# Layer 0's experts: the third bias enters as a product ahead of the gate's scaling, and the lower halves are shared by two engines

## What was changed

The third bias is no longer added after the scaling. `b3 / gate` enters the bank of the third product ahead of the scaling by `gate`: rows of `1 / gate` (upper and lower parts, zero where the expert isn't chosen) are turned together with the gates, and one matmul of 40 rows with a selector that holds `b3` opens the accumulation. With the scaling, an expert that isn't chosen then gives zero, so the sign, the mask and the masked addition are dropped. Of the 16 lower halves of the hidden rows the even ones stay on GpSimd and the odd ones go to VectorE. Two filler matmuls per step go. The selectors grow from 7 to 10 units, and each now takes a cast and a subtraction on GpSimd.

```diff
@@ -86,7 +86,8 @@
 ALL_UNITS = sum(N_UNITS.values())
 STAGED, RING = 6, 12
 
-SELECT = layout(("one8", 8 * P), ("pair8", 4 * P), ("pair16", 8 * P))
+SELECT = layout(("one8", 8 * P), ("pair8", 4 * P), ("pair16", 8 * P), ("b3", E0 * P))
+BIAS_ROWS = 5 * E0
 SELECT_UNITS = -(-SELECT["cols"] // UNIT)
 
 
@@ -160,6 +161,7 @@
         lrec = sb("lrec", [P, NT])
         gates = sb("gates", [P, NT, E3])
         gate_mask = sb("gate_mask", [P, NT, E3])
+        lifted = sb("lifted", [P, NT, E0])
         n_routed = {0: E0 + 8 - K0, 1: E1 + 8 - K1, 2: E2 + 8 - K2, 3: E3 + 8 - K3}
         routed = {i: sb(f"routed{i}", [P, NT, n]) for i, n in n_routed.items()}
         taken = sb("taken", [P, NT, max(n_routed.values())])
...
@@ -226,11 +226,11 @@
         stage = sb("stage", [P, STAGED, UNIT])
         wh = sb("wh", [P, RING, UNIT], F32R)
         wl = sb("wl", [P, RING, UNIT], F32R)
-        select = sb("select", [2 * E3, SELECT_UNITS * UNIT], F32R)
+        select = sb("select", [BIAS_ROWS, SELECT_UNITS * UNIT], F32R)
         xnh, xnl = (sb(n, [P, B, CH], F32R) for n in ("xnh", "xnl"))
         hidh, hidl = (sb(n, [P, 3, CH], F32R) for n in ("hidh", "hidl"))
-        gates2 = sb("gates2", [P, NT, 2 * E3], F32R)
-        gateT = sb("gateT", [2 * E3, B, CH], F32R)
+        gates2 = sb("gates2", [P, NT, BIAS_ROWS], F32R)
+        gateT = sb("gateT", [BIAS_ROWS, B, CH], F32R)
         b2h, b2l = (sb(n, [2 * E3, P], F32R) for n in ("b2h", "b2l"))
 
         def f32(ap):
@@ -336,6 +336,7 @@
         LAST_OF_GROUP = {i: {g: n for n, g in enumerate(GROUP[i]) if g is not None} for i in range(4)}
         EXPERTS = {0: E0, 1: E1, 2: E2, 3: E3}
         GATES = {0: E0, 1: E1, 2: E2 + 1, 3: E3}
+        TURNED_ROWS = {i: BIAS_ROWS if i == 0 else 2 * GATES[i] for i in range(4)}
         ROUTER = {i: w("ffn", f"gate{i}") for i in range(4)}
         F_BASE = [{n: 0 for n in F}]
         for i in range(3):
@@ -418,7 +419,11 @@
 
                 for u in range(SELECT_UNITS):
                     pool.wait_ge(staged[u % STAGED], 16 * (u // STAGED + 1))
-                    nc.gpsimd.tensor_copy(select[:, u * UNIT:(u + 1) * UNIT], stage[0:2 * E3, u % STAGED, :]).then_inc(unstaged, 1)
+                    pool.wait_ge(unstaged, u)
+                    nc.gpsimd.tensor_copy(select[:, u * UNIT:(u + 1) * UNIT], stage[0:BIAS_ROWS, u % STAGED, :]).then_inc(pool_step, 1)
+                    pool.wait_ge(pool_step, u + 1)
+                    lo = select[4 * E0:BIAS_ROWS, u * UNIT:(u + 1) * UNIT]
+                    nc.gpsimd.tensor_tensor(lo, stage[4 * E0:BIAS_ROWS, u % STAGED, :], f32(lo), ALU.subtract).then_inc(unstaged, 1)
                 pool.wait_ge(unstaged, SELECT_UNITS)
                 pool.sem_inc(select_ready, 1)
 
...
@@ -452,6 +457,8 @@
                 def rest(n):
 
                     pool.wait_ge(X["hh"], n + 1)
+                    if n >= 1:
+                        pool.wait_ge(X["hl"], n)
                     if n >= 3:
                         pool.wait_ge(X["x2"], n - 2)
                     nc.gpsimd.tensor_tensor(hidl[:, n % 3, :], hid[:, n % 3, :], f32(hidh[:, n % 3, :]), ALU.subtract).then_inc(X["hl"], 1)
@@ -469,7 +476,7 @@
                         pool.sem_inc(x_ready, 1)
 
                 for n in range(N + 2):
-                    if n < N:
+                    if n < N and n % 2 == 0:
                         rest(n)
                     if n >= 2:
                         add(n - 2)
@@ -534,7 +541,7 @@
                         pe.wait_ge(s["v"], 1)
                     if i == 1 and j == 2:
 
-                        pe.wait_ge(X["xm"], len(E0_STEPS))
+                        pe.wait_ge(X["y"], len(E0_STEPS))
                     if j >= 4:
 
                         pe.wait_ge(s["vblk"], j - 3)
...
@@ -783,7 +790,7 @@
                         pe.wait_ge(F["gT"], by_chunk(0, c))
                     if n >= 1:
 
-                        pe.wait_ge(X["mk"], n)
+                        pe.wait_ge(X["on"], n)
                     mm(bank(5), selector("one8", e, 2 * E0), gateT[0:2 * E0, c, :], start=True, stop=True).then_inc(X["bc"], 1)
 
                 def hidden(n):
@@ -794,13 +801,14 @@
                         pe.wait_ge(X["x3"], n - 1)
                     pe.wait_ge(unit_ready, U0 + e + 1)
                     product(bank(n % 2), U0 + e, 0, xnh[:, c, :], xnl[:, c, :], None).then_inc(X["p1"], 1)
-                    product(bank(3 + n % 2), U0 + e, 1, xnh[:, c, :], xnl[:, c, :], None).then_inc(X["p3"], 1)
+                    mm(bank(3 + n % 2), selector("b3", e, BIAS_ROWS), gateT[:, c, :], start=True, stop=False)
+                    product(bank(3 + n % 2), U0 + e, 1, xnh[:, c, :], xnl[:, c, :], None, start=False).then_inc(X["p3"], 1)
 
                 def out(n):
                     e, c = E0_STEPS[n]
                     pe.wait_ge(X["hh"], n + 1)
                     if n >= 1:
-                        pe.wait_ge(X["xm"], n)
+                        pe.wait_ge(X["y"], n)
                     product(bank(2), U0 + e, 2, hidh[:, n % 3, :], hidl[:, n % 3, :], (X["hl"], n + 1)).then_inc(X["x2"], 1)
 
 
@@ -813,8 +821,6 @@
                         turn_gates(0, 1)
                     if n == E0 + 4:
                         keep_busy(8, 7)
-                    elif n > E0:
-                        keep_busy(2, 7)
                     if n + 2 < N:
                         gate(n + 2)
                         hidden(n + 2)
@@ -1142,9 +1148,6 @@
 
                         act.wait_ge(X["x3"], n - 1)
                     nc.scalar.activation(gate_on[:, n % 2, :], bank(5), ACT.Copy).then_inc(X["on"], 1)
-                    if n >= 4:
-                        act.wait_ge(X["xm"], n - 3)
-                    nc.scalar.activation(mk[:, n % 4, :], bank(5), ACT.Sign).then_inc(X["mk"], 1)
 
                 def hidden(n):
                     b1 = w("ffn", "b1_0", E0_STEPS[n][0], E0_STEPS[n][0] + 1)
@@ -1490,7 +1493,10 @@
                 total, inverse, most = some(lsum, c), some(lrec, c), some(lmax, c)
                 if i == 0:
 
-                    own(v_.scalar_tensor_tensor(gt_, some(routed[0], c, E), 1e-30, mask, ALU.max, ALU.mult))
+                    own(v_.tensor_scalar(lg, some(routed[0], c, E), 1e-30, None, ALU.max))
+                    v_.tensor_tensor(gt_, lg, mask, ALU.mult)
+                    own(v_.reciprocal(lg, lg))
+                    own(v_.tensor_tensor(some(lifted, c), lg, mask, ALU.mult))
                 elif i == 2:
 
                     own(v_.tensor_scalar(most, some(top8, c)[:, :, 8 - K2], 1e-8, float(np.float32(1.0 - 1e-8)), ALU.max, ALU.min))
@@ -1511,7 +1517,14 @@
                 G = GATES[i]
                 upper = some(gates2, c, G)
                 own(v_.tensor_copy(upper, some(gates, c, G)))
-                v_.tensor_tensor(some(gates2, c)[:, :, G:2 * G], some(gates, c, G), f32(upper), ALU.subtract).then_inc(F["gates"], 1)
+                ins = v_.tensor_tensor(some(gates2, c)[:, :, G:2 * G], some(gates, c, G), f32(upper), ALU.subtract)
+                if i == 0:
+
+                    inverse, upper = some(lifted, c), some(gates2, c)[:, :, 2 * G:3 * G]
+                    own(v_.tensor_copy(upper, inverse))
+                    v_.tensor_copy(some(gates2, c)[:, :, 4 * G:5 * G], inverse)
+                    ins = v_.tensor_tensor(some(gates2, c)[:, :, 3 * G:4 * G], inverse, f32(upper), ALU.subtract)
+                ins.then_inc(F["gates"], 1)
 
             def router(i, c, part=None):
 
...
@@ -1606,20 +1619,22 @@
                         dve.wait_ge(X["y"], n - 3)
                     v_.tensor_tensor(x3[:, n % 4, :], bank(3 + n % 2), gate_on[:, n % 2, :], ALU.mult).then_inc(X["x3"], 1)
 
+                def rest(n):
+
+                    dve.wait_ge(X["hh"], n + 1)
+                    dve.wait_ge(X["hl"], n)
+                    if n >= 3:
+                        dve.wait_ge(X["x2"], n - 2)
+                    v_.tensor_tensor(hidl[:, n % 3, :], hid[:, n % 3, :], f32(hidh[:, n % 3, :]), ALU.subtract).then_inc(X["hl"], 1)
+
                 def multiply(n):
                     e, c = E0_STEPS[n]
-                    dve.wait_ge(X["mk"], n + 1)
                     dve.wait_ge(X["x2"], n + 1)
-                    if n >= 2:
-                        dve.wait_ge(X["y"], n - 1)
-                    v_.scalar_tensor_tensor(x2m[:, n % 2, :], bank(2), w("ffn", "b2_0", e, e + 1), mk[:, n % 4, :],
-                                            ALU.add, ALU.mult).then_inc(X["xm"], 1)
-                    dve.wait_ge(X["xm"], n + 1)
                     dve.wait_ge(X["x3"], n + 1)
                     if n >= 2:
 
                         dve.wait_ge(X["ya"], n - 1)
-                    v_.scalar_tensor_tensor(ye[:, n % 2, :], x3[:, n % 4, :], w("ffn", "b3_0", e, e + 1), x2m[:, n % 2, :],
+                    v_.scalar_tensor_tensor(ye[:, n % 2, :], bank(2), w("ffn", "b2_0", e, e + 1), x3[:, n % 4, :],
```

(16 more changed lines are left out.)

## The program it belongs to

```python
def _L0_ffn_ref(x, gate_w, w1, b1, w2, b2, w3, b3, sw1, sw2, sw3):   # x: 1024 tokens x 128
    ...
    scores = jax.nn.softmax(logits.astype(jnp.float32), axis=-1)
    top_vals, idx = jax.lax.top_k(scores, K)                          # K = 2 of E = 8
    weights = jnp.take_along_axis(scores, idx, axis=1).astype(x.dtype) * ROUTE_SCALE
    xs = xt[:, None, :] * weights[:, :, None]
    for e in range(E):
        mask = (idx == e).astype(x.dtype)
        h = jax.nn.silu(jnp.einsum('tkd,hd->tkh', xs, w1[e]) + b1[e])
        x2 = jnp.einsum('tkh,dh->tkd', h, w2[e]) + b2[e]
        x3 = jnp.einsum('tkd,hd->tkh', xs, w3[e]) + b3[e]
        y = y + jnp.sum(x2 * x3 * mask[:, :, None], axis=1)
    z = jax.nn.silu(xt @ sw1.T) * (xt @ sw2.T) @ sw3.T
    return (y + z).reshape(B, S, D)
```

## The kernel as it stood

| | |
|---|---|
| three runs | 559.96, 558.61, 556.02 us; median 558.61 |
| the profiled execution | 554.48 us, span 552.5 us |
| TensorE, matmul | busy 503.2 us (91%) |
| VectorE | busy 388.8 us (70%) |
| ScalarE | busy 281.2 us (51%) |
| GpSimd | busy 150.9 us (27%) |
| chain that ended last | PE 61%, DVE 17%, ACT 12%, issue 5%, POOL 4% |

### Its profile

How to read it: one execution, slowest core, us unless ns; L and a number is a source line. 1 busy time by engine, 2 the same in 40 slices (tenths; PEclk the granted TensorE clock), 3 DMA queues, 4 the chain that set the end, 5 groups by cost and what they waited for, 6 DMA issues and landing times.

```text
span 552.5 us, 6698 instructions
## 1 busy us (share of the span) xinstructions
PE 503.2 (91%) x2125; PEld 316.1 (57%) x2125; DVE 388.8 (70%) x810; ACT 281.2 (51%) x472; POOL 150.9 (27%) x154
## 2 busy tenths in 40 slices
PE   5789889989988979999899999999988999889996
PEld 2467755556446746665656677777733333345663
DVE  1878447999877668656458988888853654668875
ACT  4054525775814544561164455555465868755442
POOL 1498500577776000430000038404700000000000
PEclk9999999999959999999799999999988999999999
DMA  8422100000025000110000002201000000000000
GB/s 310 185 58 59 30 1 1 1 0 1 0 81 173 15 1 1 43 44 1 0 1 1 1 30 87 57 1 30 15 0 0 1 1 1 0 1 1 1 19 19
DMA packets 9827, 17.53 MB, mean 32 GB/s; under 512 B 1217, under 2 KB 8641, under 8 KB 9538
## 3 DMA queue, kind: packets, MB, share of 16 engines
q1 hardware_dynamic: 9794, 17.12, 9.5%
HBM read 16.59 MB, written 0.52 MB: 31 GB/s over the span
## 4 chain that ended last, share of the span: by engine, by line
PE 61%; DVE 17%; ACT 12%; issue 5%; POOL 4%; DMA 1%; DVEq 0%; SPq 0%; POOLq 0%; PEldq 0%; ACTq 0%
PE ps L660 11%; PE ps L664 10%; PE ps L661 10%; PE ps L591 3%; PE ps L511 3%; PE ps L726 3%; PE ps L516 3%; PE ps L900 2%; DVE arena L1586 2%; ACT arena L1233 1%; ACT arena L1234 1%; ACT arena L1235 1%; PE ps L949 1%; POOL arena L445 1%; PE ps L564 1%
## 5 line engine op out<-in xcount | busy, mean ns | idle before, releaser
L1130 ACT ACTIVATE hidh<-arena 128x512 fp32r<-128x512 f32 x82 | 51.8, 632 | 76.4 <-DVE arena L1586 74.2
L660 PE MATMUL ps<-xnh,wh 128*128 128x512 f32 x196 | 83.5, 426 | 3.9 <-DVE arena L1577 2.3
L664 PE MATMUL ps<-xnl,wh 128*128 128x512 f32 x196 | 77.6, 396 | 0.0
L661 PE MATMUL ps<-xnh,wl 128*128 128x512 f32 x196 | 77.1, 393 | 0.0
L432 POOL CAST wh<-stage 128x384 fp32r<-128x384 f32 x49 | 25.5, 521 | 176.1 <-PE ps L664 167.3
L1586 DVE TENSOR_TENSOR arena<-ps,arena 128x512 f32<-128x512 f32 x72 | 49.5, 687 | 22.0 <-PE ps L726 21.8
L1545 DVE TENSOR_TENSOR hidl<-arena,hidh 128x512 fp32r<-128x512 f32 x82 | 58.9, 718 | 7.0 <-ACT hidh L1130 2.2
L434 POOL TENSOR_TENSOR wl<-stage,wh 128x384 fp32r<-128x384 f32 x49 | 59.2, 1207 | 3.9
L660 PEld LDWEIGHTS ps<-xnh,wh 128*128 128x128 f32 x196 | 37.1, 189 | 19.1 <-issue 10.7
L660 PE MATMUL ps<-hidh,wh 128*128 128x512 f32 x98 | 43.8, 447 | 4.6 <-ACT hidh L1130 2.5
L1123 ACT ACTIVATE arena<-ps 128x512 f32<-128x512 f32 x64 | 38.1, 599 | 17.6 <-PE ps L664 16.7
(11 more groups left out here) (248 smaller groups left out, 895.4 us busy)
## 6 DMA issues: line engine op xcount, KB each, us to landing
stage<-in_units SPq DMA_DIRECT2D x56, 192.0 KB, 2.4
w_heads<-in_heads SPq DMA_DIRECT2D x1, 1676.0 KB, 8.6
w_heads<-in_dft SPq DMA_DIRECT2D x1, 1280.0 KB, 5.8
w_a<-in_a SPq DMA_DIRECT2D x1, 580.0 KB, 8.9
xT<-in_x SPq DMA_DIRECT2D x1, 512.0 KB, 3.6
out<-xT SPq DMA_DIRECT2D x2, 256.0 KB, 2.0
w_a<-in_a SPq DMA_DIRECT2D x1, 411.5 KB, 5.0
w_base<-in_base SPq DMA_DIRECT2D x1, 336.0 KB, 4.0
```

Of the source, the lines that this page charges most:

```text
L660: mm(o, unit_part(wh, u, n), hi, start=start, stop=False)
L661: mm(o, unit_part(wl, u, n), hi, start=False, stop=False)
L664: return mm(o, unit_part(wh, u, n), lo, start=False, stop=stop)
L1130: nc.scalar.activation(hidh[:, m % 3, :], hid[:, m % 3, :], ACT.Copy).then_inc(s["hh"], 1)
```

## On the chip

The edit cost 1.2% of the run time.

| | kernel before | changed kernel |
|---|---|---|
| median of 20 executions | 557.21 us | 560.80 us |
| ratio to the kernel before | 1 | 1.0115, 95% interval 1.0072 to 1.0157 |
| the profiled execution, span | 554.48 us, 552.5 us | 563.10 us, 561.3 us |

The change makes the kernel a little slower: by the ratio 0.0115 x 557.2 = 6.4 us, between 4.0 and 8.7. The disturbed executions, among them one of the changed kernel of 960.77 us, are left out of the ratio but not of the medians, which is why these lie closer together.

What follows compares the result with a forecast made beforehand. The prediction took TensorE (54.02 of 57 us busy) and VectorE (52.20) to share the limit of layer 0's expert loop. Sum: 558.6 - 4.5 (loop) + 5.5 (start) = 559.6 us, range 553 to 565.

Steps and rivals of the forecast that it cites:

- no change over 1%: Whole kernel: time within 1% of the kernel before, chance 0.58; faster by over 1% 0.2, slower by over 1% 0.22.
- The start, +5.5 us: Start of attention: ten selector casts and subtractions on GpSimd end near 29.9 us, 6.2 us late; 5.5 us reach the end.
- VectorE's relief: Expert loop of layer 0: without masked bias additions and with the last product reading PSUM, VectorE drops to some 42 to 45 us.
- The prediction's own terms, 52.20 - 19 + 10 to 13: VectorE in the loop: 52.20 us busy, 19 freed; back come lower halves, 6 to 9, and router operations, 4.
- The extra router operations: Second chunk in the expert loop: six more small router operations on VectorE, each up to 1272 ns, put at 4 us.
- The loop, -4.5 us: Expert loop of layer 0: TensorE becomes the sole limit, only its waits can shrink; 4.5 us off, hardly over 8.
- a net gain of 1 us of work: TensorE in the expert loop: 16 bias products come, 12 fillers go, at 0.26 us each, adding 1 us net.

## Review

### Why the prediction was right in its total and wrong in the loop

The forecast was 559.6 us, in the range 553 to 565, with no change over 1% as the likeliest case. The measured 560.8 us lies within; the ratio of 1.0115 is just past that 1%, on the slower side. Part of the closeness is the base: the sum started from 558.6 us, the median of three runs, where that of twenty is 557.2. The prediction had both signs of the sum as +5.5 us for the start and -4.5 us for the expert loop of layer 0. The first held, the second didn't.

**Main cause of the slowdown.** There are two. The first: ten subtractions on selector units, put on GpSimd's queue ahead of attention. They move attention's first subtraction from 23.75 to 29.93 us and the first gate product of the expert loop from 94.06 to 100.53 us. The kernel before with only this new start had its loop at 100.48 us, unchanged inside at 60.59 us, and measured a ratio of 1.0119; the changed kernel with only these subtractions gone started its loop at 94.41 us and measured 1.0033 instead of 1.0115 (0.9981 to 1.0086 against 1.0072 to 1.0157). The second: the bias product costs the loop 7.2 us (63.82 us with it, 56.60 without), more than the 4.0 us that all the rest of the change gained there (from 60.59). With both taken back, that is without the subtractions and with the bias product stretched by zero rows from 40 to 128, the loop started at 93.81 us, took 57.92 and the ratio was 0.9946 (0.9903 to 0.9989).

**The start, +5.5 us: right in its mechanism, of the right order in its size.** It priced a selector unit by a weight unit of 1.76 us, though it touches few partitions, and had the ten end near 29.9 us; the trace shows 29.93. It then took "most of this", 5.5 us, to the end. At the start of the expert loop all of it was still there, 6.47 us. How much reached the end is less sure: the ratio of 1.0119 for the new start alone means 6.6 us with an interval from 1.2 to 12, and the estimate at equal clocks below means about 4.

**VectorE's relief: right.** The masked addition gone, the last product down from 1185 to 745 ns now that it reads PSUM, and VectorE at some 42 to 45 us: it is busy 44.87 us in the whole loop of 63.82. (The prediction's own terms, 52.20 - 19 + 10 to 13, add up to 43.2 to 46.2.) The Trainium skill says in "GPSIMD Engine Reference", Specifications, that GpSimd shares its SBUF interfaces with VectorE and names instructions with two SBUF inputs among those in contention. The trace agrees: the last product took 1185 ns with both inputs in SBUF and 745 with one in PSUM. The eight lower halves on VectorE, with both inputs in SBUF, took 0.68 us each in the five cases in which GpSimd stood still, and 0.85, 1.03 and 1.43 us in the three in which it worked beside them. The extra router operations were put at 4 us and cost about 0.6: the nine from the clamp to the last subtraction sum to 3.27 us, where the three of before took 2.66.

**The loop, -4.5 us: this step failed.** The prediction said that "TensorE hardly drops", by "a net gain of 1 us of work", with each bias product and each filler at 0.26 us, which is the loop's busy time over its matmuls. A product of 40 rows between products of 128 rows costs 0.62 us, so 16 of them are 9.9 us and not 4.2; the 12 fillers that went (two in each of six steps of the second chunk, not in every step) give back 2.6 (0.22 us each). That is a net of +7.3 us of TensorE time, in a loop where all its waits together were 60.59 - 57.14 = 3.45 us. That TensorE becomes the sole limit and only its waits can shrink was right (they fell from 3.45 to 0.61 us); the size of the product was wrong, and with it the sign of the term. That the few rows are the reason is shown by the bias product stretched to 128 rows: it adds 0.23 us and the loop takes 57.97 us instead of 63.82. The trace of before had the number: the gate product, of 16 rows, stands between the same neighbours.

The kernel before, TensorE alone, around the gate product of the second step:

```profile
95.49 0.39 PE L661 MATMUL ps<-xnh,wl 128*128 128x512 f32 x1
95.72 0.40 PE L664 MATMUL ps<-xnl,wh 128*128 128x512 f32 x1
96.05 0.50 PE L787 MATMUL ps<-gateT,select 16*128 16x512 f32 x1
96.47 0.50 PE L660 MATMUL ps<-xnh,wh 128*128 128x512 f32 x1
96.81 0.39 PE L661 MATMUL ps<-xnh,wl 128*128 128x512 f32 x1
```

From 95.72 to 96.81 are 1.09 us, of which two distances of 0.23 are its neighbours' own: 0.63 us for one product of few rows. At that price the prediction's sum would have been 558.6 + 5.5 + 7.3 - 3.5 = 568, above its range, if all waits had gone. The measured loop is +3.2 us instead of 7.3 - 3.5 = 3.8.

**Two errors that met.** By the landmarks the changed kernel is 9.7 us behind at the end of the loop (164.35 against 154.65 us), and the ratio says 6.4 (4.0 to 8.7). The rest of the program is the same in both, and its length in the profiled executions moves with the granted clock. The stretch from the first product of attention 1 to a product that both have (L516 in the kernel before, L523 in the changed one), first the kernel before, then the changed one:

```profile
154.65:198.45 43.80, 38.13 (x228) 25.94 (x228) 30.93 (x84) 15.86 (x28) 17.45 (x22) 0.85 0.26 85
```

```profile
164.35:203.09 38.74, 32.25 (x227) 23.10 (x228) 28.80 (x81) 15.85 (x28) 15.46 (x21) 1.00 0.29 96
```

The changed kernel won 5.1 us there at a mean clock of 1.00 against 0.85. In the next stretch, up to the same product one layer later, it lost 7.4. The kernel before, then the changed one:

```profile
198.45:281.10 82.65, 78.06 (x322) 49.72 (x322) 51.97 (x123) 31.41 (x57) 11.12 (x12) 0.96 0.05 15
```

```profile
203.09:293.09 90.00, 84.74 (x323) 54.09 (x323) 51.90 (x123) 31.62 (x57) 11.55 (x12) 0.89 0.05 14
```

From the loop's end to the end of the span the seven profiled kernels took 391.8 to 398.0 us, with the same program there. So one execution of each says little about the total.

All executions together say more, since the mean granted clock of each is on record and the span follows it: the kernel before spanned 547.5 to 549.8 us at 0.986 and 556.1 to 556.7 at 0.961. A straight line through the executions of all kernels falls by 3.7 us for 0.01 of clock. By that line, compared at the same mean clock, the spans differ from that of the kernel before by these estimates:

| | behind at the loop's end (us) | whole span at equal clock (us, 95%) |
|---|---|---|
| changed kernel (19 executions) | 9.7 | +5.9 (5.0 to 6.7) |
| without the subtractions (10) | 3.6 | +2.3 (1.2 to 3.3) |
| bias product of 128 rows (10) | 3.8 | 0.0 (-1.1 to 1.0) |
| no bias product (10) | 2.4 | -0.9 (-1.9 to 0.2) |
| kernel before with the new start (4) | 6.4 | +4.0 (2.5 to 5.5) |
| 128 rows and no subtractions (12) | -2.9 | -3.5 (-4.6 to -2.5) |

The changed kernel ran in another session than the rest, which weakens its row; the one execution of 960.77 us is left out of it. Two things follow, as estimates. A higher clock on average didn't give the missing 3 to 4 us back: the mean is 0.972 for the changed kernel and 0.973 to 0.974 for the kernel before. And the two costs fare differently: the 128 rows save 5.9 us at the end as in the loop, while the new start costs about 4 us at the end and 6.4 at the loop. Where the other 2 us are taken up behind the loop, the runs don't show. So the total came out near for a reason that the prediction didn't have: a loop forecast 7.7 us too short was partly made up for in what follows it.

### What to carry to other kernels

Price an added matmul by the distance of starts around one of the same rows in the same company, not by busy time over count: where short and full contractions alternate, padding the short one with zero rows to 128 took it from 0.62 to 0.23 us, with the start of the loop where it was (100.47 us against 100.53). When VectorE and TensorE limit a loop together, work moved from one to the other gains at most the waits of the second, here 3.5 us of 60.6, unless the second loses work too. And preparation for a late stage that stands in an in-order queue ahead of an early one delays the early one: ten subtractions of 0.98 us, whose results nothing needs before the expert loop, made that loop start 6.1 us later, of which by the estimate above about 4 remained at the end.

The gate product of 16 rows has the same price in every one of these kernels, 0.63 us. Stretched to 128 rows too, the sixteen of them would take 16 x 0.40 = 6.4 us less TensorE time. No run tried it, and VectorE may then limit the loop.

### What the runs showed of the hardware that was not expected

- A matmul of 16 or 40 rows by 512 columns, between matmuls of 128 rows at a granted clock of 1.00 (the level of 2.4 GHz), lengthens the sequence by 0.62 to 0.63 us; one of 128 rows lengthens it by 0.23. The weight load of that of 40 rows started 0.32 us after the product ahead, with its own product; that of 128 rows started together with the product ahead, 0.23 us before its own.
- On GpSimd a subtraction of 8x384 took 0.98 us and one of 128x384 1.00 us; a cast of 40x384 took 0.50 us and one of 128x384 0.51 us. Partitions left out saved nothing here. The subtraction of 128 partitions, in the kernel before:

```profile
30.90 1.00 POOL L434 TENSOR_TENSOR wl<-stage,wh 128x384 fp32r<-128x384 f32 x1
```

- On VectorE a subtraction of 128x512 with both inputs in SBUF took 0.68 us while GpSimd stood still and up to 1.43 us beside a GpSimd operation; a product with one input in PSUM took 0.73 to 0.75 us in all sixteen cases, beside GpSimd or not.
